# Mixture of experts after a recurrent mixer: weighted rows added into the output by accumulating indirect DMAs instead of a combining stage

### What does this kernel compute?

```python
def reference(x, Wi, Wf, Wg, conv_i, conv_f, g_norm, Wo, ln_gamma, ln_beta, gate_w, w1, w2, c, wmod):
    # x: (16, 512, 256) float32; 8 experts, 2 of them per token, hidden width 512
    mod = (silu(c) @ wmod).reshape(16, 6, 1, 256)
    sa, ca, ga, sb, cb, gb = (mod[:, n] for n in range(6))
    ga, gb = ((2 * (g >= 0) - 1) * max(abs(g), 0.25) for g in (ga, gb))
    h = layernorm(x) * (1 + ca) + sa
    x = x + ga * hgrn(h)          # projections, causal conv, gated recurrence, RMS norm, projection
    h = layernorm(x) * (1 + cb) + sb

    rn = layernorm(h) * ln_gamma + ln_beta
    probs = softmax(rn @ gate_w.T, axis=-1)
    rw, sel = top_k(probs, 2)
    comb = sum(one_hot(sel, 8) * rw[..., None], axis=1)
    hid = gelu(einsum('nc,efc->enf', h, w1))
    y = einsum('enf,ecf->enc', hid, w2)
    return x + gb * einsum('enc,ne->nc', y, comb)
```

### What does the change do?

The combining stage is removed. SyncE stores `X` to the output during the mixer, batch by batch. Each routed row in `sorted_x` now carries, behind its 256 values, the token number, the first pick, the two softmax shares P1 and P2 and the 256 values of the gain, 517 words in place of 258. The shares are computed per batch in the mixer by a tanh on ScalarE and seven small VectorE operations. In the expert stage the rows are loaded in two pieces, the values and, one block later, the tail. VectorE takes the weighted and gained rows out of PSUM, in two operations per block, where ScalarE did it in one. GpSimd adds them into the output by indirect DMAs with an add, and issues those of block i only when both of block i-1 have landed. The padding is 2 tiles, written to each place that needs it, in place of 30 tiles. The output has 256 spare rows for padding rows, which are cut off on the host.

```diff
--- before.py
+++ after.py
@@ -32,13 +32,15 @@
 FC = F // P
 BLK = 256
 SUB = BLK // P
-ROW = C + 2
+TOKEN, PICK, P1, P2, GAIN = range(C, C + 5)
+ROW = GAIN + C
 REGION = N + BLK
 BLOCKS = 2 * N // BLK + E - 1
 SPARE = E - 1
+EXPERT_WORDS = 8320
 STAGE = (M * E * F + FC * E * C) // B
 HW = TAPS + T
-ARENA = 15056
+ARENA = 16000
 S = 64.0
 S2 = S * S
 
...
@@ -76,10 +78,7 @@
 
 
         mod_rows = nc.dram_tensor("mod_rows", [B, 4 * C], F32, kind="Internal").ap()
-        sorted_x = nc.dram_tensor("sorted_x", [E * REGION + SPARE * BLK, ROW], F32, kind="Internal").ap()
-
-        expert_y = nc.dram_tensor("expert_y", [2 * N + (E + SPARE) * BLK, C], F32, kind="Internal").ap()
-
+        sorted_x = nc.dram_tensor("sorted_x", [E * REGION + BLK, ROW], F32, kind="Internal").ap()
 
         X = sb("X", [P, TILES, C])
         WEH = sb("WEH", [P, B * STAGE], F16)
...
@@ -344,12 +340,12 @@
                                                    ALU.subtract).then_inc(bias_sb, 1)
                 dve.wait_ge(mod_ok, 2 * M + 2 * M * M)
 
-                for q, r, first in ((0, 0, 0), (1, 3, C)):
+                for q, r, first, unit in ((0, 0, 0, 1.0), (1, 3, C, 1 / S2)):
                     gain = bank[q][0:B, first:first + C]
-                    link(nc.vector.tensor_scalar(sign_sb[:, 0], gain, 0.0, 2.0, ALU.is_ge, ALU.mult))
+                    link(nc.vector.tensor_scalar(sign_sb[:, 0], gain, 0.0, 2.0 * unit, ALU.is_ge, ALU.mult))
                     link(nc.vector.tensor_scalar(sign_sb[:, 1], gain, -1.0, 0.25, ALU.mult, ALU.max))
                     link(nc.vector.tensor_tensor(sign_sb[:, 1], sign_sb[:, 1], gain, ALU.max))
-                    link(nc.vector.scalar_tensor_tensor(rows_sb[:, r], sign_sb[:, 0], -1.0, sign_sb[:, 1],
+                    link(nc.vector.scalar_tensor_tensor(rows_sb[:, r], sign_sb[:, 0], -unit, sign_sb[:, 1],
                                                         ALU.add, ALU.mult))
                 link(nc.vector.tensor_copy(rows_sb[:, 1], bank[0][0:B, C:2 * C]))
...
@@ -423,18 +420,16 @@
 
         at = [0]
 
-        padding = place(at, [(E + SPARE) * SUB, ROW])
-        after_padding = at[0]
+        padding = place(at, [SUB, ROW])
         assert at[0] <= mixer_end
-        spread = place(at, [TILES, E])
-        ratio = place(at, [TILES])
-        denom = place(at, [TILES])
-
-        skipped, row, which_f = (place(at, [BLOCKS]) for _ in range(3))
+        skipped, row = (place(at, [BLOCKS]) for _ in range(2))
         reached, jumps = place(at, [BLOCKS, E]), place(at, [BLOCKS, E])
         cnt, nblk, cum, jump, no = (place(at, [E]) for _ in range(5))
         cnt_i = place(at, [E], I32)
         free_i = place(at, [E], I32)[0:1]
+        assert at[0] <= EXPERT_WORDS
+        at = [EXPERT_WORDS]
+        which_f = place(at, [BLOCKS])
         from_row, which = (place(at, [BLOCKS], I32)[0:1] for _ in range(2))
         assert at[0] <= dead_end
         table_dve, table_ok, padding_ok, padded = map(sem, ("table_dve", "table_ok", "padding_ok", "padded"))
...
@@ -466,7 +461,10 @@
         stats3, moments3 = count("stats3", J), count("moments3", J)
         scored, var3, rstd3 = count("scored", 1), count("var3", 1), count("rstd3", 1)
         score_in, top_ok, picked = count("score_in", J), count("top_ok", J), count("picked", J)
-        kept, pick_f = count("kept", 2), count("pick_f", 2)
+        pick_f = count("pick_f", 2)
+        gain_in, stored = count("gain_in", 16), sem("stored")
+        spread_ok, tanh_s, weigh, prob_ok = (count("spread_ok", 1), count("tanh_s", 1), count("weigh", 5),
+                                             count("prob_ok", 1))
         hot_ok, hot2_ok = count("hot_ok", 2), count("hot2_ok", 1)
         counted, rank_ok, base_ok = count("counted", 1), count("rank_ok", 1), count("base_ok", 1)
         own_rank, slot_f, slot_ok = count("own_rank", 2), count("slot_f", 1), count("slot_ok", 1)
...
@@ -515,20 +513,33 @@
                         sp.dma_start(mod_cs.rearrange("p q c -> p (q c)"),
                                      mod_rows[bass.ds(b, 1), C:3 * C].to_broadcast([P, 2 * C])
                                      ).then_inc(cs_in.sem, 16)
+                    if has(c):
+                        x1_ok.wait(sp, c)
+                        sp.dma_start(out[bass.ds(c * T, T), :].rearrange("(j p) c -> p j c", p=P),
+                                     X[:, bass.ds(c * J, J), :]).then_inc(stored, 16)
+
+                        scattered.wait(sp, c - 2)
+                        gain_in.wait(sp, c - 1)
+                        sp.dma_start(h2[1 - s][:, :, GAIN:ROW],
+                                     mod_rows[bass.ds(c, 1), 3 * C:4 * C].unsqueeze(1).to_broadcast([P, J, C])
+                                     ).then_inc(gain_in.sem, 16)
 
                 sp.dma_start(X[:, J:2 * J, :], x[T:2 * T, :].rearrange("(j p) c -> p j c", p=P)
                              ).then_inc(x_in.sem, 16)
-                steps(sp, step, ahead=4)
-                sp.wait_ge(padding_ok, 2)
-
-                sp.dma_start(sorted_x[E * REGION:E * REGION + SPARE * BLK, :].rearrange("(s p) c -> p s c", p=P),
-                             padding[:, E * SUB:(E + SPARE) * SUB]).then_inc(padded, 16)
+                steps(sp, step, ahead=4, behind=2)
+                sp.wait_ge(padding_ok, 3)
+
+                sp.dma_start(sorted_x[E * REGION:E * REGION + BLK, :].rearrange("(s p) c -> p s c", p=P),
+                             padding).then_inc(padded, 16)
+                sp.dma_start(out[N:N + BLK, :].rearrange("(s p) c -> p s c", p=P), padding[:, :, 0:C]
+                             ).then_inc(stored, 16)
                 sp.wait_ge(free_ok, 1)
                 for e in range(E):
                     first = sp.value_load(free_i[0:1, e:e + 1], min_val=0, max_val=E * REGION - BLK)
                     sp.dma_start(sorted_x[bass.ds(first, BLK), :].rearrange("(s p) c -> p s c", p=P),
-                                 padding[:, e * SUB:(e + 1) * SUB]).then_inc(padded, 16)
+                                 padding).then_inc(padded, 16)
                 sp.wait_ge(padded, 16 * (E + 1))
+                sp.wait_ge(stored, 16 * (B + 1))
 
             @block.gpsimd
             def _(pool):
@@ -565,6 +576,8 @@
                     if has(d):
                         slot_ok.wait(pool, d)
                         tagged.wait(pool, d)
+                        prob_ok.wait(pool, d)
+                        gain_in.wait(pool, d)
                         settle()
                         scatter(h2[s], range(SOON))
                     if has(b):
...
@@ -687,6 +700,9 @@
                     if has(a):
                         square(a, 0)
                         tanh(1)
+                    if has(c):
+                        spread_ok.wait(act, c)
+                        nc.scalar.activation(flat(spread), flat(spread), ACT.Tanh, scale=0.5).then_inc(tanh_s.sem, 1)
 
                 steps(act, step, behind=2)
 
...
@@ -762,6 +777,20 @@
                                                 ALU.mult).then_inc(scaled2.sem, 1)
                     if has(d):
 
+                        tanh_s.wait(dve, d)
+                        nc.vector.tensor_scalar(above, spread, -1.0, 1.0, ALU.mult, ALU.add).then_inc(weigh.sem, 1)
+                        weigh.wait(dve, d, 1)
+                        nc.vector.reciprocal(above, above).then_inc(weigh.sem, 1)
+                        weigh.wait(dve, d, 2)
+                        nc.vector.scalar_tensor_tensor(spread, spread, 1.0, above, ALU.add,
+                                                       ALU.mult).then_inc(weigh.sem, 1)
+                        weigh.wait(dve, d, 3)
+                        nc.vector.tensor_reduce(denom, spread, AX.X, ALU.add).then_inc(weigh.sem, 1)
+                        weigh.wait(dve, d, 4)
+                        nc.vector.reciprocal(h2[s][:, :, P1], denom).then_inc(weigh.sem, 1)
+                        weigh.wait(dve, d, 5)
+                        nc.vector.tensor_tensor(h2[s][:, :, P2], spread[:, :, 1], h2[s][:, :, P1],
+                                                ALU.mult).then_inc(prob_ok.sem, 1)
                         counted.wait(dve, d)
                         nc.vector.tensor_tensor(rank, ahead.rearrange("p (j e) -> p j e", e=E),
                                                 base[:].unsqueeze(1).to_broadcast([P, J, E]),
...
@@ -834,6 +861,9 @@
                             top_ok.wait(dve, c, j + 1)
                             settle()
                             nc.vector.max_index(picks[:, j], top_b[:, j], logit_b[:, j]).then_inc(picked.sem, 1)
+                        prob_ok.wait(dve, c - 1)
+                        nc.vector.tensor_tensor(spread, top_b, top_b[:, :, 0:1].to_broadcast([P, J, E]),
+                                                ALU.subtract).then_inc(spread_ok.sem, 1)
                         picked.wait(dve, c)
                         for i in range(2):
```

(201 more changed lines are left out.)

11 lines of the change are left out of this document (2 added, 9 removed).

### Where does the old version spend its time?

One profiled execution on the slowest core, in us unless ns is written; L12 is line 12 of the kernel. 1 busy time (PEld: TensorE's weight loads), 2 busy tenths in 40 slices (PEclk: granted clock), 3 DMA queues, 4 the chain that ended last, 5 costly groups with the idle time before them and its releaser, 6 DMA issues. The chain is left out here.

```text
span 1079.8 us, 23632 instructions
## 1 busy us (share of the span) xinstructions
PE 856.6 (79%) x6272; PEld 646.6 (60%) x6273; DVE 754.9 (70%) x2039; ACT 465.9 (43%) x826; POOL 491.1 (45%) x460
## 2 busy tenths in 40 slices
PE   4799898888898998888207999999999999993000
PEld 3356465555555555555206889889889888882000
DVE  4578988888888988887634555555555555552997
ACT  3366555556565455454103344434433443341331
POOL 1024766666666766666640333333333333332444
PEclk9799988889899988888557999999999999997555
DMA  4211122222222122122172333332333333324996
GB/s 137 86 51 57 44 81 89 83 88 88 88 93 67 65 83 88 58 73 83 45 210 70 99 84 92 98 98 84 93 96 98 86 93 94 98 78 128 350 344 218
DMA packets 82349, 112.18 MB, mean 104 GB/s; under 512 B 9280, under 2 KB 69184, under 8 KB 82320
## 3 DMA queue, kind: packets, MB, share of 16 engines
q1 hardware_dynamic: 69360, 76.31, 24.6%
q0 software_dynamic: 12960, 35.54, 9.0%
HBM read 63.88 MB, written 47.94 MB: 104 GB/s over the span
## 5 line engine op out<-in xcount | busy, mean ns | idle before, releaser
L1053 POOL DMA_INDIRECT expert_y<-arena x142 | 139.9, 985 | 281.5 <-ACT arena L1098 241.1
L553 POOL DMA_INDIRECT sorted_x<-arena x128 | 128.1, 1001 | 64.3 <-issue 35.6
L1179 PE MATMUL bank<-arena,WEH 128*128 128x256 f16 x568 | 156.0, 275 | 0.0
L1180 PE MATMUL bank<-arena,WEH 128*128 128x256 f16 x568 | 155.9, 275 | 0.0
L1181 PE MATMUL bank<-arena,WEL 128*128 128x256 f16 x568 | 155.9, 274 | 0.0
L1195 PE MATMUL bank<-WEH,arena 128*128 x568 | 154.9, 273 | 0.0
L1197 PE MATMUL bank<-WEH,arena 128*128 x568 | 154.8, 273 | 0.0
L1196 PE MATMUL bank<-WEL,arena 128*128 x568 | 154.8, 273 | 0.0
L1092 ACT ACTIVATE arena<-bank 128x512 f32<-128x512 f32 x142 | 84.8, 597 | 93.5 <-PE bank L1181 93.5
L1135 DVE TENSOR_SCALAR arena<-arena 128x512 f16<-128x512 f32 x142 | 60.6, 427 | 74.6 <-ACT arena L1092 70.5
L1098 ACT ACTIVATE arena<-bank 128x512 f32<-128x512 f32 x71 | 42.4, 597 | 149.8 <-PE bank L1197 149.8
(11 more groups left out here) (181 smaller groups left out, 2047.7 us busy)
## 6 DMA issues: line engine op xcount, KB each, us to landing
arena<-sorted_x SPq DMA_DIRECT2D x71, 258.0 KB, 3.0
arena<-expert_y SPq DMA_DIRECT2D x32, 512.0 KB, 5.7
X<-in_x SPq DMA_DIRECT2D x16, 512.0 KB, 5.0
arena<-in_w SPq DMA_DIRECT2D x16, 512.0 KB, 3.3
out_x<-X SPq DMA_DIRECT2D x16, 512.0 KB, 4.4
arena<-mod_rows SPq DMA_DIRECT2D x32, 128.0 KB, 5.3
arena<-mod_rows SPq DMA_DIRECT2D x16, 256.0 KB, 4.6
expert_y<-arena POOLq DMA_INDIRECT x142, 2.6
```

Source lines behind the costliest of these rows:

```text
L553: pool.indirect_dma_start(sorted_x, bass.IndirectOffsetOnAxis(ap=slots_b[:, i:i + 1], axis=0), buffer[:, i % J], None).then_inc(scattered. ...
L1053: pool.indirect_dma_start(expert_y, bass.IndirectOffsetOnAxis(ap=index[s][:, t:t + 1], axis=0), yo[s][:, t], None).then_inc(y_out[s].sem, 16)
L1179: nc.tensor.matmul(dst, WEH[:, cols], xh[s][:, m], start=m == 0, stop=False)
L1180: nc.tensor.matmul(dst, WEH[:, cols], xl[s][:, m], start=False, stop=False)
```

### What were the times without the change?

| | before |
|---|---|
| median of 3 runs | 1079.49 us (1079.05 to 1080.38) |
| profiled execution, its own time | 1081.75 us |
| its span | 1079.8 us |
| TensorE matmul busy | 856.6 us (79%) |
| VectorE busy | 754.9 us (70%) |
| ScalarE busy | 465.9 us (43%) |
| GpSimd busy | 491.1 us (45%) |
| mean DMA rate over the span | 104 GB/s |

### What was predicted before the run?

It took the expert blocks to be bound by the wait for the previous block's accumulates, a 6.3 us loop against TensorE's 5.67. Sum: 1079.5 - 87 + 43 + 12 = 1047, said as 1045 us, range 1000 to 1115.

### Did it help?

Slower: a run takes 6.5% more time than it did.

The changed kernel takes 1150.62 us (median of 4, 1147.31 to 1151.61), against 1079.27 us before: a ratio of 1.065, 95% interval 1.0629 to 1.0671. It is 71 us slower.

A forecast was written before the change was run, and what follows sets the result against it.

The forecast's parts named there:

- the loop: Expert blocks, GpSimd: two issues, landing and restart, 5.3 us with old landings against TensorE's 5.67; 6.3 us with accumulates.
- the price of the accumulate: Expert stage: reading the row added to, estimated at 1.0 us per block, making the stage 71 x 0.6 = 43 us longer.
- The restart: Expert blocks: time from a landing until GpSimd issues again, estimated at 0.8 us.
- the mixer: Mixer: short chain of dependent VectorE operations and scattered rows of twice the length, 0.8 us a batch, 12 us over 16.
- the way to the other side: Expert stage: accumulate costs 2.5 us more than a plain scatter, loop 7.8 us, stage 150 us longer, kernel 1155; slower 0.22.
- TensorE would set the pace: Expert stage: if the accumulate costs under 0.4 us, TensorE still sets the pace and the kernel takes near 1005 us.
- The combining stage: End of kernel: the stage falls away whole, new end a few microseconds after the last accumulate lands, 87 us off.
- the hand-over: Between mixer and experts: left at no change.
- VectorE could take over ScalarE's work: Expert stage: VectorE, five tenths busy, takes over ScalarE's eviction; no time was added for it.

### Why was the prediction wrong?

The prediction said 1045 us and faster; the kernel takes 1150.6 us, against 1079.3 before.

**The main cause is that every block's accumulating scatter must wait until that of the block before has landed, and that an accumulate is too slow for this.** The loop is the spacing of a block's two issues, the landing of the second and a restart (from that landing to the next block's first issue), 2.0 + 4.7 + 0.8 = 7.5 us in the middle of the stage, and it replaces TensorE's 5.66 us a block; over 70 blocks the expert stage grows from 396.4 to 517.0 us. Both halves are needed. With plain scatters in place of adds and the wait kept, the kernel took 1070.8 us. With adds kept and the wait removed (odd blocks into another array) it took 1073.3 us. Each gives back nearly 80 us. With neither it took 1064.7 us, so the wait alone is worth 6 us, the add alone 9, and the two together 86.

**The step that failed is the price of the accumulate in that loop.** The prediction had seen the loop, and put it at 5.3 us with plain scatters and 6.3 us with adds, from an allowance of 1.0 us that no row showed. Measured in the prediction's own terms, the add costs 2.2 us: the second issue follows the first by 2.0 us in place of 1.26 (an issue takes 1.58 us, median, in place of 0.96), and the later landing takes 4.7 us where the prediction took 3.2. (Against the run with plain scatters, where a block's second one lands in 2.9 us, median, it is about 2.5 us.) The restart, an estimate of 0.8 us, was right. Against a limit of 5.66 us that turns 0.6 us a block into 1.7, and 43 us into 121. Together with the mixer's 20 us more and the 3.5 us less at the end, both below, these 78 us are 101 of the 104 us between the sum of 1047 us and the 1150.6 us measured. The prediction named a dear accumulate as the way to the other side, with 2.5 us and 1155 us, and gave it too little weight: the loop had only 0.4 us of room, so nearly all of the unknown price would show. That 1155 us came so near is in part luck: it took the stage 150 us longer, where 121 were measured, and the mixer 12 us, where 32 were. The Trainium skill (DMA: Bandwidth & Descriptors, Anatomy of one DMA — SWDGE (gpsimd) path) fits a DMA from GpSimd by 2.0 us plus its bytes over 436 kB per us, an estimate of 2.3 us for these 128 KB. The plain scatters of the run without adds come near it, at 2.4 us at the least and 3.0 at the median; the adds of the changed kernel do not, at 3.6 to 5.1 us. The Trainium skill (DMA: Bandwidth & Descriptors, Rules for kernel authors) says why the wait is there: an accumulate reads its destination and writes it later, and what lands in between is lost. No run here tried it.

**A second bound stood right behind the first, and the prediction had no term for it.** It held that if an add cost little, TensorE would set the pace and the kernel take 1005 us. With plain scatters and no wait the kernel took 1064.7 us, at 6.26 us a block. The reason is program order on SyncE: the load of the next rows is issued behind the load of a tail (token number, shares and gain of a block's rows), which waits until VectorE has taken an earlier block out of PSUM; it lands just as TensorE wants the rows. With the rows' load moved ahead of it the kernel took 1022.1 us, at 5.66 us a block. The same move in the changed kernel itself gained nothing (1153.0 us), since the late load is hidden under the loop of the adds. So these 42.6 us are no part of the 71 us by which the changed kernel is slower, but whoever repairs the adds alone finds them. With the early load in both kernels, taking out add and wait together is worth 131 us (1153.0 to 1022.1). What adds without the wait would take with the early load, no run shows.

**The combining stage came off as predicted.** From the start of the last multiplication to the end it was 99.4 us and is 15.9, a gain of 83.5 us where 87 were taken.

**The mixer and hand-over cost more than predicted.** The first block's multiplications by w2 come 31.6 us later, where 12 us were taken. Of this, the mixer's last residual add is 29.9 us later, 2.0 us a batch in place of 0.8; the hand-over, taken at no change, is 1.7 us longer. With the gain's columns loaded once instead of for each batch the kernel took 1145.5 us, and the last residual add came 3 us sooner. What makes up the rest is not settled: VectorE's chain for the shares, rows of twice the length and the stores of x are all still in that run, and none was taken out by itself. The traces give the nearest suspect. Over eight batches in the middle of the mixer (from one residual add to the eighth after it), before and after (span, then busy us of TensorE, its weight loads, VectorE, ScalarE and GpSimd, then the granted clock):

```profile
209.80:453.70 243.90, 217.31 (x1268) 136.86 (x1267) 213.02 (x658) 132.68 (x232) 156.42 (x146) 0.90 0.25 80
```

```profile
216.30:477.90 261.60, 223.78 (x1262) 140.89 (x1261) 223.74 (x695) 133.56 (x240) 157.71 (x145) 0.86 0.45 139
```

A batch takes 2.2 us more there (243.9 and 261.6 us for eight), and VectorE is busy 1.3 us more in it (213.0 and 223.7 us). TensorE, with as many multiplications, is granted 0.86 of its full clock where it was 0.90. That VectorE's chain is what holds the batches up is argued from this and not shown.

**That VectorE could take over ScalarE's work was judged rightly.** The prediction let VectorE take the rows out of PSUM in ScalarE's place at no cost, since it stood five tenths busy. With this left in and the other two bounds removed, TensorE was busy for 300 of 300 us.

### What carries over to other kernels?

When a change turns free-running DMAs into a chain of one waiting for the landing of another, count the whole loop (all issues, the last landing, the restart) against the pace of the stage; where it has no room, measure the new kind of DMA before relying on it. Accumulating into one destination can be taken off the path by giving alternate blocks destinations of their own, but those must be summed again at some cost, which no run here measured. In the program of an engine that issues loads in order, put the load that the busiest engine waits for ahead of loads that wait for late results; and when two bounds overlap, removing one shows nothing of the other until the larger is gone.

### What was not expected of the hardware?

- An accumulating indirect DMA of 128 rows of 1 KB takes 1.58 us to issue and 4.1 us (median) to land, where a plain one takes 0.96 and 3.0 us.
- A small VectorE operation can stand for 2 us beside a large one of GpSimd. In the changed kernel's mixer (timeline: start us, length us):

```profile
307.23 2.35 POOL L574 TENSOR_TENSOR arena<-arena 128x1024 f32<-128x1024 f32 x1 [1.78 <-DVE arena L776]
...
307.55 2.07 DVE L785 SCALAR_TENSOR_TENSOR arena<-arena 128x32 f32<-128x32 f32 x1
...
309.66 0.18 DVE L788 TENSOR_REDUCE arena<-arena 128x4 f32<-128x32 f32 x1
```

The operation L785 has 32 elements per partition, as have L781, which takes 0.17 us, and L801, which also has two inputs and takes 0.18 us. L785 ends as GpSimd's addition of 1024 elements does. The Trainium skill (GPSIMD Engine Reference, Specifications) says that GpSimd shares its SBUF interfaces with VectorE, and that the contention comes with VectorE operations of two SBUF inputs among others; L785 has two, and the trace agrees, with 2.07 us. Before the change another operation at this place, L772, had the same delay (0.18 to 2.20 us, 2.09 at the median), so the delay did not come with the change.
